# Four spare pieces for the high parts of a split matrix, and two form halves reloaded later

## The edit

There are four spare pieces in place of two: the two of `spare`, and two more in the fourth slot of `work`, which the forms give up (they now take turns in three slots). The high part of piece t goes into the upper half of piece t - 4. By that the upper halves that were the last to be free are others: the high halves of rows 6 and 7 of form 0 no longer go back beside the rest of it, but into the room of the last two T3 pieces, in a transfer of their own, which waits for the last low part and stands in SyncE's order behind the result of tile 15. TensorE waits for it ahead of row 6 of part 5 of the first pair.

```diff
-SPARES = 2
+SPARES = 4
+OWN_SPARES = 2
...
-FORM_SLOTS = 4
+FORM_SLOTS = 3
...
-        work = sb("work", [P, FORM_SLOTS, WIDE])
+        work = sb("work", [P, FORM_SLOTS + 1, WIDE])
...
         def l_hi(t):
-            return spare[:, t, :] if t < SPARES else upper(t - SPARES)
+            if t < OWN_SPARES:
+                return spare[:, t, :]
+            if t < SPARES:
+                return form16[:, FORM_SLOTS, (t - OWN_SPARES) * WIDE:(t - OWN_SPARES + 1) * WIDE]
+            return upper(t - SPARES)
...
+            if f == 0 and i >= HALF - (SPARES - OWN_SPARES):
+                g = G - 1
...
-                own = HALF - SPARES if f == 2 else HALF
+                own = {0: HALF - (SPARES - OWN_SPARES), 1: HALF, 2: HALF - OWN_SPARES}[f]
...
+            def reload_rest():
+
+                sp.wait_ge(l_lo_ready, PIECES)
+                moved = SPARES - OWN_SPARES
+                sp.dma_start(L16[:, HALF - moved:HALF, N * 2 - WIDE:N * 2],
+                             t_forms[0].rearrange("i p (h c) -> h p i c", h=2)[0, :, HALF - moved:HALF]).then_inc(t_rest, 16)
...
             for e in range(PLAIN_TILES - PAIR, TILES - 1):
+                if e == PLAIN_TILES:
+                    reload_rest()
                 result(e)
...
+                    if q == 0 and ORDER[k] == 5 and i == HALF - (SPARES - OWN_SPARES):
+                        pe.wait_ge(t_rest, 16)
```

More of the change, by code:

```diff
@@ L165, in gnn_layer @@
         hbuf = sb("hbuf", [P, QUARTERS * UNITS, 2, WIDE], F16)
-        spare = sb("spare", [P, SPARES, WIDE], F16)
+        spare = sb("spare", [P, OWN_SPARES, WIDE], F16)
         g16 = sb("g16", [P, 2, 2, WIDE], F16)
@@ L186, in gnn_layer @@
         w_sum, w_sb = (res[:, 1, i * P:(i + 1) * P] for i in range(2))
-        deg = work[:, 3, 0:4 * T].rearrange("p (i t) -> p i t", i=4)
+        deg = work[:, 2, 0:4 * T].rearrange("p (i t) -> p i t", i=4)
         deg_part = work[:, 0, 0:T * G].rearrange("p (t c) -> p t c", t=T)
@@ L254, in back_hi @@
             mt, g = back_at[f]
-            if f == 2 and i >= HALF - SPARES:
+            if f == 2 and i >= HALF - OWN_SPARES:
                 g = 0
+            if f == 0 and i >= HALF - (SPARES - OWN_SPARES):
+                g = G - 1
             return L16[:, mt + i, (2 * g + 1) * WIDE:(2 * g + 2) * WIDE]
@@ L340, in gnn_layer @@
         t_in = [sem(f"t_in{f}") for f in range(3)]
+        t_rest = sem("t_rest")
         s_chain = sem("s_chain")
@@ L512, in reload_form @@
                 back = t_forms[f].rearrange("i p (h c) -> h p i c", h=2)
-                own = HALF - SPARES if f == 2 else HALF
+                own = {0: HALF - (SPARES - OWN_SPARES), 1: HALF, 2: HALF - OWN_SPARES}[f]
                 sp.dma_start(L16[:, mt:mt + own, hi], back[0, :, 0:own]).then_inc(t_in[f], 16)
-                if own < HALF:
-                    sp.dma_start(L16[:, T - SPARES:T, WIDE:2 * WIDE], back[0, :, own:HALF]).then_inc(t_in[f], 16)
+                if f == 2:
+                    sp.dma_start(L16[:, T - OWN_SPARES:T, WIDE:2 * WIDE], back[0, :, own:HALF]).then_inc(t_in[f], 16)
                 sp.dma_start(L16[:, mt:mt + HALF, lo], back[1]).then_inc(t_in[f], 16)
+            def reload_rest():
[3 more added lines that the diff above has]
+                             t_forms[0].rearrange("i p (h c) -> h p i c", h=2)[0, :, HALF - moved:HALF]).then_inc(t_rest, 16)
             def result(e):
```

## The computation

```python
h = jnp.maximum(_layernorm(x, axis=-1), 0.0)          # x: 8 x 2048 x 128
HW = jnp.einsum('bnf,fo->bno', h, W)                  # W: 128 x 128
A_norm = jax.nn.relu((A + A.T) * 0.5)                 # A: 2048 x 2048
D = jnp.sum(A_norm, axis=1)
d_inv_sqrt = jnp.where(D > 0, jnp.where(D > 0, D, 1.0) ** (-0.5), 0.0)
L_norm = eye - d_inv_sqrt[:, None] * A_norm * d_inv_sqrt[None, :]
out = x + relu(jnp.einsum('nm,bmo->bno', L_norm, HW))
```

## The kernel as it stood

| what | before |
| --- | --- |
| time, median of 3 | 400.79 us (400.69 to 401.0) |
| span of the profiled execution | 398.9 us |
| TensorE (PE) busy | 376.0 us, 94% |
| VectorE (DVE) busy | 313.7 us, 79% |
| ScalarE (ACT) busy | 188.9 us, 47% |
| PE busy from 62 to 72, 72 to 82, 82 to 92, 92 to 102 us | 10.00, 10.00, 9.38, 10.00 us |
| DMA from 248 to 254 us | 349 GB/s |

### Its profile

One profiled execution on the slowest core, in us unless ns is written; L12 is line 12 of the kernel. 1 busy time (PEld: TensorE's weight loads), 2 busy tenths in 40 slices (PEclk: granted clock), 3 DMA queues, 4 the chain that ended last, 5 costly groups with the idle time before them and its releaser, 6 DMA issues.

```text
span 398.9 us, 6166 instructions
## 1 busy us (share of the span) xinstructions
PE 376.0 (94%) x2144; PEld 201.9 (51%) x2144; DVE 313.7 (79%) x612; ACT 188.9 (47%) x410; POOL 117.6 (29%) x253
## 2 busy tenths in 40 slices
PE   3569899999999999999999999999999999999995
PEld 3559754444454444445454445444544544454454
DVE  2866899899799887999878679967966796679246
ACT  1575976879876777867754133212211121113001
POOL 0495006688778235553511120400000000000000
PEclk9997999999999999999999999999999999999999
DMA  8999997022226431342254049921130122012203
GB/s 253 387 387 387 384 282 222 26 58 77 80 81 207 139 104 53 128 141 77 87 178 134 27 124 353 287 79 54 53 106 2 53 80 80 2 53 81 80 26 107
DMA packets 69567, 55.00 MB, mean 138 GB/s; under 512 B 2848, under 2 KB 58272, under 8 KB 69536
## 3 DMA queue, kind: packets, MB, share of 16 engines
q1 hardware_dynamic: 69536, 54.60, 42.9%
HBM read 39.91 MB, written 14.68 MB: 137 GB/s over the span
## 4 chain that ended last, share of the span: by engine, by line
PE 76%; DVE 15%; issue 3%; DMA 2%; ACT 2%; SPq 1%; DVEq 0%; ACTq 0%
PE ps L1273 11%; PE ps L1275 10%; PE ps L1274 10%; PE ps L1263 10%; PE ps L1258 10%; PE ps L1257 10%; PE ps L1171 4%; DVE S L861 4%; DVE stats L812 2%; DMA S<-in_adj_dram 2%; PE ps L1208 2%; DVE S L828 2%; PE ps L1309 2%; PE ps L1311 2%; PE ps L1310 2%
## 5 line engine op out<-in xcount | busy, mean ns | idle before, releaser
L1257 PE MATMUL ps<-S,hbuf 128*128 128x512 f16 x240 | 91.0, 379 | 0.6 <-ACT S L704 0.6
L1258 PE MATMUL ps<-S,hbuf 128*128 128x512 f16 x240 | 91.0, 379 | 0.0
L1263 PE MATMUL ps<-S,hbuf 128*128 128x512 f16 x256 | 76.1, 379 | 0.2 <-DVE S L861 0.2
L1275 PE MATMUL ps<-S,hbuf 128*128 128x512 f16 x152 | 57.6, 379 | 0.0
L1274 PE MATMUL ps<-S,hbuf 128*128 128x512 f16 x152 | 57.6, 379 | 0.0
L1273 PE MATMUL ps<-S,hbuf 128*128 128x512 f16 x152 | 57.6, 379 | 0.0
L744 ACT ACTIVATE g<-ps 128x512 f16<-128x512 f32 x31 | 18.3, 595 | 68.1 <-DVE ps L941 32.0
L683 ACT ACTIVATE ps<-hbuf,lnt 128x128 f32<-128x128 f32 x112 | 44.9, 449 | 5.8 <-DVE hbuf L818 5.8
L861 DVE SCALAR_TENSOR_TENSOR S<-S,dneg 128x512 f16<-128x512 f32 x54 | 40.2, 752 | 2.1 <-ACT S L704 1.6
L1263 PEld LDWEIGHTS ps<-S,hbuf 128*128 128x128 f16 x256 | 24.9, 98 | 30.7 <-DVE S L861 1.0
L1257 PEld LDWEIGHTS ps<-S,hbuf 128*128 128x128 f16 x240 | 23.4, 98 | 27.8 <-issue 1.1
(11 more groups left out here) (144 smaller groups left out, 697.4 us busy)
## 6 DMA issues: line engine op xcount, KB each, us to landing
S<-in_adj_dram SPq DMA_DIRECT2D x15, 1024.0 KB, 14.5
hbuf<-in_x_dram SPq DMA_DIRECT2D x64, 128.0 KB, 3.1
sums<-in_x_dram SPq DMA_DIRECT2D x32, 256.0 KB, 2.9
out_dram<-sums SPq DMA_DIRECT2D x31, 256.0 KB, 2.3
t_forms<-work SPq DMA_DIRECT2D x24, 256.0 KB, 3.0
S<-t_forms SPq DMA_DIRECT2D x5, 1024.0 KB, 9.8
S<-in_adj_dram SPq DMA_DIRECT2D x2, 512.0 KB, 13.5
S<-t_forms SPq DMA_DIRECT2D x1, 768.0 KB, 11.1
```

The lines of the kernel that those rows point to most:

```text
L1257: nc.tensor.matmul(acc, hbuf[:, u, 0, at:at + P], l_hi(t), start=(i == 0), stop=False)
L1258: nc.tensor.matmul(acc, hbuf[:, u, 1, at:at + P], l_hi(t), start=False, stop=False)
L1263: last = nc.tensor.matmul(acc, hbuf[:, u, 0, at:at + P], l_lo(t), start=False, stop=(i == T - 1))
L1275: last = nc.tensor.matmul(acc, a_lo, b_hi, start=False, stop=ends)
```

## Measured

Change in run time: +0.23%.

The kernel with the change takes 401.71 us (median of 12 runs, 400.51 to 402.53), the kernel before 400.78 us in runs beside it (400.31 to 401.0): a ratio of 1.0023, with a 95% interval of 1.0015 to 1.003. It is slower by about 0.9 us, and its runs lie much further apart.

A forecast was written before the change was run, and what follows sets the result against it. TensorE was taken to bound the kernel nearly everywhere behind 60 us. 400.8 us less 0.7 for the spares plus 1.2 for the reload stall gave 401.3 us, with 400.2 to 402.3 in 8 of 10 cases.

The forecast's parts named there:

- 0.7 for the spares: First column stage: with four spare pieces ScalarE runs four places ahead, so most of TensorE's 0.8 us of waits go; 0.7 us off.
- 1.2 for a wait on the late reload: Row 6 of part 5: TensorE arrives at 263.7 us, the reload lands at 264.9; about 1.2 us, paid in full.
- The case held likeliest: Whole kernel: time within 0.2% of before, chance 0.45.
- slower by over 0.2%: Whole kernel: time over 0.2% above that of before, chance 0.40.
- The third form slot costs nothing: Forms taking turns in three slots: no visible cost, as a slot is written again only some ten turns later.
- let the queue drain 0.7 us earlier: SyncE's queue: 256 KB taken from the first reload saves 0.7 us, so the late reload is issued at 262.0, not 262.7 us.
- The reload itself, put at 2.9 us: Late reload of the two form halves: 2.9 us for its 256 KB, a little under the store's 3.5 us, giving 264.9.
- The strongest way to a slower kernel: Queue drains no earlier and the reload shares it with the load in front, landing at 266: stall 2.3 us, 402.4 us.
- The way to a faster kernel: Late reload lands in time for TensorE: 400.1 us or a little less; faster by over 0.2% had chance 0.15.

## Review

### Why the prediction was right on the whole, and its stall too small

The prediction was 401.3 us, made of 400.8, less 0.7 for the spares, plus 1.2 for a wait on the late reload (the transfer of its own that brings back the two form halves). Measured: 401.71 us, which by medians is 400.7 less 0.6 plus 1.6. Both terms missed to the same side. The case held likeliest, within 0.2% of before at 0.45, was missed by little: the ratio is 1.0023, its interval 1.0015 to 1.003, and slower by over 0.2% had 0.40. The main cause of the slower time is that wait. The reload stands in SyncE's order behind the store of tile 15 and its landing, and TensorE, which has no slack behind it, comes to the row that needs it before it has landed: with the reload moved ahead of that store and nothing else changed, the kernel took 400.1 us, 1.6 us less.

- **The spares take most of TensorE's 0.8 us of waits for high and low parts of the matrix away, 0.7 us: right, at 0.6 us.** With the reload out of the way the change gains 400.71 - 400.1 = 0.6 us, and in the trace the first matmul of the parts (the stage behind the plain products) starts at 236.09 in place of 236.70 us. ScalarE's and VectorE's waits for each other's parts of the matrix, made while the plain products run, shrink. These are waits of the kernel before, ScalarE's from 60 to 236 us and VectorE's from 60 to 104:

```profile
ACT S L704 <- DVE S L861: 5.8, 10, 1.0
...
DVE S L861 <- ACT S L704: 1.6, 2, 0.8
```

  After the change ScalarE has no wait of the first kind left among its long ones, and VectorE's is halved:

```profile
DVE S L878 <- ACT S L721: 0.8, 1, 0.8
```

  Of 5.8 us of ScalarE's waits TensorE gets 0.6, since it had waited little. ScalarE itself gains little either: it now waits 1.8 us longer for low parts of the normalised input, and 3.3 us for GpSimd, for which it did not wait before. First its wait before, then its two after the change:

```profile
ACT ps L683 <- DVE hbuf L818: 5.8, 7, 1.3
```

```profile
ACT ps L700 <- DVE hbuf L835: 7.6, 7, 2.1
ACT ps L700 <- POOL lnt L618: 3.3, 1, 3.3
```

  Not all of TensorE's wait at 88 us went: the high part came earlier, but there it now waits for a low part of the normalised input, which VectorE had ready at nearly the same time.
- **The third form slot costs nothing: right in the time.** With that alone the kernel took 400.69 us against 400.71. ScalarE did wait 1.7 us once for a store of a form, which the prediction didn't see, and TensorE never felt it.
- **The stall on the reload is about 1.2 us, paid in full: the mechanism was right, its size too small.** The change with its reload earlier takes 400.1 us, the change as it is 401.71: a median price of 1.6 us. As far as the profiles show, the step that was mis-sized is when the reload is issued. The prediction let the queue drain 0.7 us earlier, because 256 KB less go out in the first reloads. No such gain is regular. From the first matmul of the parts to the load of tile 17, which is issued when the store of tile 14 has landed behind those reloads, it took 21.0, 22.0 and 22.0 us in the three profiles with 256 KB less, and 21.7 and 22.2 us in the two with the whole reload. The time of that drain differs by a microsecond between the profiled runs of the change and of the change with its reload earlier, which issue the same transfers up to there, and a longer drain is a longer stall. The profiled run of the change is at the short end, with 21.0 us: its stall was 1.04 us and its time 401.12 us, 1.02 us over the 400.1 us without a stall. The profiled run of the kernel before with the late reload alone had a drain of 22.0 us and a stall of 2.24 us. The reload itself, put at 2.9 us, took 2.95 to 3.2 us. With the reload ahead of the store of tile 15 a drain of 22.0 us did no harm, as the reload landed 1.4 us before it was needed. That the drain varies in this way would also explain why the runs of the change lie 2.0 us apart and those with the earlier reload 0.35 us. This is argued from the profiles, as the other runs have none; whether the clock fell behind the stall in some of them, as it did in the run with the stall of 2.24 us, isn't shown.
- **The strongest way to a slower kernel, 402.4 us by a stall of 2.3 us if the queue does not drain earlier and the reload shares it with the load in front, is what some runs come near:** the slowest took 402.53 us. With the late reload put alone into the kernel before, the profiled run did both: the reload was issued at 262.64 us, 0.42 us behind the load, landed 3.2 us later, and TensorE stalled 2.24 us.
- **The way to a faster kernel, 400.1 us by a reload that lands in time, is what the earlier reload made:** 400.1 us.

### What to carry to other kernels

A transfer that an engine will wait for has its price in its place in the queue's order, not in its size: list all that the issuing queue waits for ahead of it, landings of stores included, and put it ahead of any wait that it doesn't need. Looser coupling of two helper engines is worth no more than the time that the bounding engine waits for them: here 5.8 us of ScalarE's waits were 0.8 us of TensorE's, and brought 0.6. If a change widens the spread of the runs, look for a wait that ends on a transfer.

### What the runs showed of the hardware

A stand of TensorE can cost more than its length. After one of 2.24 us, in a single profile, the granted clock fell about half a microsecond behind the restart: it was 0.61 and 0.54 in the two stretches from 266 to 270 us, most of them at the lower of its two levels (1.2 GHz in place of 2.4), and 1.00 again behind them. That cost another 1.68 us. After the stand of 1.04 us in the changed kernel it stayed at 1.00. The Trainium skill, "TensorE: Matmul & The Clock Gate", section "Wait — 56ns, not 53.3ns?", gives starts of 512-column matmuls 426.7 ns apart at the lower level and 215.7 ns at the higher; the trace agrees, with 0.43 and 0.216 us.

A transfer of 256 KB takes several times as long to land as its bytes need, even alone. In the kernel before, a store with nothing beside it lands in 2.3 us; the load that waits for it is issued then:

```profile
271.57 0.38 SPq L468 DMA_DIRECT2D out_dram<-sums  x1
273.88 0.37 SPq L462 DMA_DIRECT2D sums<-in_x_dram  x1
```

In the changed kernel the store of tile 15 took 3.11 us and the late reload 2.95, each issued 0.42 us behind a load of the same size. The bytes of one such transfer would take 0.75 us at the 349 GB/s seen while the large reloads ran.
